# Cross-attention and a soft mixture of experts: operands laid out by the host, whole float32 products, weights stationary for gate and up

## The diff under test

- The host lays out the inputs: x with tokens first, the context transposed and padded, all weights by partition, the three matrices of an expert side by side (one load of 1.5 MB), biases and gains as columns, rows already repeated.
- The first element's keys, the queries, scores, attention output, routing and combine use whole float32 operands in a single product; the values, the second element's keys and down keep halves. A product that lands in a bank is moved by one copy, on ScalarE or VectorE.
- Gate and up hold the weights stationary and move the slots, 128 columns at a time, so the hidden values come out transposed; the biases are added by ScalarE's Gelu and by VectorE's multiply. Only Wd and the hidden values are rounded and split.
- The bias fills, the transposes of the context and of the hidden values, and the matmuls at line 562 are gone. The ring of weights holds five experts.
- A combine product of the second element takes a pair of experts shifted by one. The orders on all engines are new.

```diff
-RING = 3
-PLACES = (0, 1, 2)
+RING = 5
+DOWN_RING = 3
...
-        def project_k(b, i):
-            pe.wait_ge(s_ctxT_lo, DC * (b + 1))
-            pe.wait_ge(s_w_lo[WK], 2)
-            product(take_turn("k", b, i)[:, 0:MP], [ ... ]).then_inc(s_made, 1)
+        def first_keys(c, i):
+            if i == 0:
+                pe.wait_ge(s_ctx_in[c], 16)
+                pe.wait_ge(s_k_in[c], 16)
+            dst = take_turn("k", 0, i) if c == 0 else turn_bank("k", 0, i)
+            mm = pe.matmul(dst[:, 0:MP], w_s[WK][:, c, i * P:i * P + P], cT[0][:, c, :], start=c == 0, stop=c == DC - 1)
...
         def gather_slots(b, u):
-            product(take_turn("s", b, u), [(x2_hi[b][:, toks], x2_lo[b][:, toks], disp_hi[:, columns], disp_lo[:, columns])]
-                    ).then_inc(s_made, 1)
+            pe.matmul(take_turn("s", b, u), x2[:, b, c * P:c * P + P], half_of(disp[:, b, :], half),
+                      start=True, stop=True).then_inc(s_made, 1)
...
         def project_hidden(e, w):
-            pe.matmul(dst, pick[:, e:e + 1].to_broadcast([P, R]), bias_rows[:, w, :], start=True, stop=False)
-            product(dst, [
-                tuple(expert_slots(half, c, e) for half in (sl_hi, sl_lo))
-                + tuple(half[:, at, c * F:c * F + F] for half in (w_hi, w_lo)) for c in range(DC)], first=False
-            ).then_inc((s_gate_t, s_up_t)[w], 1)
+            for f in range(FC):
+                for c in range(DC):
+                    first = w * PIECE + c * F + f * P
+                    mm = pe.matmul(dst[:, f * R:f * R + R], wraw[:, e % RING, first:first + P], expert_slots(c, e),
+                                   start=c == 0, stop=c == DC - 1)
+            mm.then_inc((s_gate_t, s_up_t)[w], 1)
...
-        def transpose_hidden(e):
-            for i in range(FC):
-                mm = pe.transpose(bank(HIDDEN_BANK)[:, i * R:i * R + R], hid[:, e % 2, i * P:i * P + P], ident[:])
...
-        def combine(k):
-            for b in range(B):
-                product(bank(OUT_BANKS[b], N)[:, 0:D], [
-                    (cmb_hi[:, b, k, :], cmb_lo[:, b, k, :], eo_hi[:, k % 2, b, :], eo_lo[:, k % 2, b, :])],
-                    first=False, last=k == EP - 1).then_inc(s_cb_t, 1)
+        def combine(b, k):
+            pe.matmul(bank(OUT_BANKS[b], N)[:, 0:D], cmb[:, b, k, :], eo[:, b, 2 if wrap else k % 2, :],
+                      start=k == 0, stop=k == WRAP).then_inc(s_cb[b], 1)
...
+        for e in range(4, E):
+            project_hidden(e, GATE)
+            project_hidden(e, UP)
+            down(e - 1)
+            combine((e - 3) % 2, (e - 3) // 2)
...
         def hidden_gate(e):
-            act.activation(gate[:, e % 2, :], bank(GATE_UP_BANKS[GATE]), ACT.Gelu).then_inc(s_gelu, 1)
+            for f in range(FC):
+                done = act.activation(gate[:, e % 2, f, :], bank(GATE_UP_BANKS[GATE])[:, f * R:f * R + R], ACT.Gelu,
+                                      bias=bias_of(e, GATE, f))
```

More of the change, by code:

```diff
@@ L72, in build @@
[L72 to L78, removed]
+        build(nc, stack, x, ctxT, Wq, Wk, Wv, Wo, rows, cols_in, slot_embeds, experts, bd, out)
+def build(nc, stack, x, ctxT, Wq, Wk, Wv, Wo, rows, cols_in, slot_embeds, experts, bd, out):
@@ L80, in sem, with pair_of_sems, at @@
     def sem(name):
         return stack.enter_context(nc.semaphore(name))
+    def pair_of_sems(name):
+        return [sem(f"{name}{b}") for b in range(B)]
+    def at(name, shape, offset, dtype=F32):
+        return nc.alloc_sbuf_tensor_at(name, shape, dtype, offset=SBUF_START + offset)
     ps = stack.enter_context(nc.psum_tensor("banks", [P, 8, 512], F32))
[L88 to L96, removed]
@@ L133, in both @@
[L133 to L143, removed]
@@ L152, in build @@
[L152 to L171, removed]
@@ new lines, in own @@
+    def own(name, shape, dtype=F32):
+        n = 4
+        for s in shape[1:]:
+            n *= s
+        return at(name, shape, room(n), dtype)
+    weights_at = room(RING * PLACE)
+    wraw = at("weights_raw", [P, RING, 3 * PIECE], weights_at)
+    down_at = room(DOWN_RING * 2 * PIECE * 4)
+    wd = at("down_halves", [P, DOWN_RING, 2, PIECE], down_at, F32R)
+    slots_at = room(DC * B * ES * 4)
+    slots = at("slots", [P, DC, EP, 2 * B, S], slots_at)
+    hidden_at = room(16384)
+    gate, hid = at("gate", [P, 2, FC, R], hidden_at), at("hidden", [P, 2, FC, R], hidden_at + 4096)
@@ new lines, in build, with place @@
+    h_hi = at("hidden_hi", [P, 2, FC, R], hidden_at + 8192, F32R)
+    h_lo = at("hidden_lo", [P, 2, FC, R], hidden_at + 12288, F32R)
+    def place(i):
+        return weights_at + i * PLACE
+    Wq_s = at("Wq_s", [P, DC, INNER], place(0))
+    w_s = [at(f"w{w}_raw", [P, DC, INNER], place(0) + 4096 * (w + 1)) for w in range(2)]
+    se_in = at("se_in", [P, ST, D], place(1))
+    Wo_s = at("Wo_s", [P, IC, D], place(1) + 8192)
+    cT = [at(f"ctxT{b}", [P, DC, MP], place(2) + b * DC * MP * 4) for b in range(B)]
@@ new lines, in build @@
+    x_in = at("x_in", [N, B, D], disp_at + ES * 4)
+    eo = own("expert_out", [P, B, 3, D])
+    acc = own("acc", [N, B, D])
+    x2 = own("x2", [N, B, D])
+    x2T = own("x2T", [P, B, DC, N])
+    res = own("res", [N, D])
+    row_in = own("row_in", [N, 3, D])
+    bd_in = own("bd_in", [E, D])
+    cs = own("comb_sumT", [E, B, N])
+    comb_by_expert = own("comb_by_expert", [N, B, E])
+    ident = own("ident", [P, P])
+    col_in = own("col_in", [P, COLS])
+    gain = own("gain", [P, 2 * DC])
@@ L271, in bank, with turn, bank_of, moved @@
+    GATE_UP_BANKS, DOWN_BANKS, OUT_BANKS, SUMS_BANK = (0, 1), (4, 5), (6, 7), 2
+    def turn(*product):
+        return [t[:3] for t in TURNS].index(product) + 1
+    def bank_of(product):
+        return TURNS[turn(*product) - 1][3]
+    def moved(*product):
+        if product in ACT_MOVES:
+            return s_act_moved, ACT_MOVES.index(product) + 1
+        return s_dve_moved, DVE_MOVES.index(product) + 1
     def bank(i, rows=P):
         return ps[0:rows, i]
-    def turn(*product):
-        return TURNS.index(product) + 1
@@ L278, in bank_of, with probs_at @@
-    def bank_of(product):
-        return LAST_BANKS[product[2]] if product[0] == "c" else TURN_BANKS[turn(*product) % 3]
-    def turn_before(*product):
-        same = [turn(*other) for other in TURNS[:turn(*product) - 1] if bank_of(other) == bank_of(product)]
-        return max(same, default=0)
     def turn_bank(*product, rows=P):
         return bank(bank_of(product), rows)
-    def slot_columns(half, b, u):
+    def probs_at(b, half):
+        return pT[2 * b + half if (b, half) != (1, 1) else 0]
@@ L303, in x2T_in, with pair_of, eo_at @@
-    def x2T_in(b):
-        return bank(ATTN_OUT_BANKS[b])[:, D:D + DC * N]
-    def embedding_columns(half, u):
-        return slot_columns(half, B - 1, u)
-    def se_quarter(i):
-        return cols(shared, i % 2 * 512, 512)
+        first = (b + e) % 2 * S
+        return slice(first, first + S)
+    def pair_of(e, b):
+        return e // 2 if b == 0 else (e + E - 1) % E // 2
+    def eo_at(e, b):
+        k = pair_of(e, b)
+        return eo[rows_of(e, b), b, 2 if b == 1 and k == WRAP else k % 2, :]
@@ L377, in _, with product @@
     def _(pe):
-        def product(dst, terms, first=True, last=True, shared_bank=False):
+        def product(dst, terms):
             end = len(terms) - 1
             for i, (l_hi, l_lo, r_hi, r_lo) in enumerate(terms):
-                pe.matmul(dst, l_hi, r_hi, start=first and i == 0, stop=False, skip_group_check=shared_bank)
-                pe.matmul(dst, l_hi, r_lo, start=False, stop=False, skip_group_check=shared_bank)
-                mm = pe.matmul(dst, l_lo, r_hi, start=False, stop=last and i == end, skip_group_check=shared_bank)
+                pe.matmul(dst, l_hi, r_hi, start=i == 0, stop=False)
+                pe.matmul(dst, l_hi, r_lo, start=False, stop=False)
+                mm = pe.matmul(dst, l_lo, r_hi, start=False, stop=i == end)
@@ L385, in product @@
             return mm
-        pe.wait_ge(s_ident, 2)
         def take_turn(*product):
-            need(pe, s_split, turn_before(*product))
+            same = [t[:3] for t in TURNS[:turn(*product) - 1] if t[3] == bank_of(product)]
+            if same:
+                pe.wait_ge(*moved(*same[-1]))
             return turn_bank(*product)
-        def transpose_embeddings(i):
-            pe.wait_ge(s_se_n, ST // 2 * (i // 2 + 1))
-            if i == 0:
-                pe.wait_ge(s_xT_lo, 1)
-            if i == 1:
-                pe.wait_ge(s_exp, H)
-            need(pe, s_seT_full, i - 1)
-            c, half = i % 2, i // 2
-            for t in range(4):
-                mm = pe.transpose(bank(SE_BANKS[i % 2])[:, t * P:t * P + P],
-                                  se_in[:, 4 * half + t, c * P:c * P + P], ident[:])
-            mm.then_inc(s_seT, 1)
@@ L462, in project_q, with scores @@
             mm.then_inc(s_made, 1)
+        def scores(b, pair):
```

(235 more changed lines are left out.)

1436 lines of the change are left out of this document (550 added, 886 removed), and 16 rows, old and new, of tables (ACT_MOVES, DVE_MOVES, TURNS).

## What the kernel has to compute

```python
x = x + xattn(layernorm(x), ctx, Wq, Wk, Wv, Wo, bo)        # 8 heads of 64, 112 queries, 375 keys, width 256
x = x + ffn(layernorm(x), ...)

def ffn(x):                                                  # E, S, F = 16 experts, 64 slots each, width 512
    x = layernorm(x, norm_g, norm_b)
    se = layernorm(slot_embeds, slot_g, slot_b) * scale
    logits = einsum('bnd,esd->bnes', x, se)
    dispatch = softmax(logits, axis=1)
    combine = softmax(logits.reshape(b, n, -1), axis=-1)
    slots = einsum('bnd,bnes->besd', x, dispatch)
    gate = gelu(einsum('besd,edf->besf', slots, Wg) + bg)
    up = einsum('besd,edf->besf', slots, Wu) + bu
    eout = einsum('besf,efo->beso', gate * up, Wd) + bd
    return einsum('bns,bso->bno', combine, eout)
```

## Baseline

| | before |
|---|---|
| time, median of 3 runs | 203.06 us (202.41 to 203.28) |
| profiled execution, span of its slowest core | 201.8 us |
| spans of the 8 cores | 198.3 to 201.8 us |
| TensorE busy | 173.3 us (86%) |
| VectorE, ScalarE, GpSimd busy | 136.9, 133.7, 110.0 us |
| TensorE's share of the chain that ended last | 64% |
| moved by DMA | 30.27 MB |
| first product of an expert | at 103.05 us |

### Its profile

The page is one execution under the profiler, slowest core; times in us unless marked ns, Lnnn a source line. Parts: engine busy times, 40 slices in busy tenths (PEclk is TensorE's granted clock), DMA queues, the critical chain, the costliest instruction groups (busy, mean ns, idle before and its releaser), DMA issues.

```text
span 201.8 us, 3707 instructions; the slowest of 8 cores (198.3 to 201.8 us)
## 1 busy us (share of the span) xinstructions
PE 173.3 (86%) x1000; PEld 147.5 (73%) x1000; DVE 136.9 (68%) x238; ACT 133.7 (66%) x262; POOL 110.0 (55%) x107
## 2 busy tenths in 40 slices
PE   3159999993997966998889999999999999999942
PEld 3159977773897864674567888898888889898831
DVE  0061598774837845687986999967979887796433
ACT  0084537885839426678979698958988887886330
POOL 5047769999992536753435055561666666367100
PEclk9999999997579999699999999999999998999996
DMA  4379886003500196333330456779788899700001
GB/s 115 110 198 235 153 224 200 3 3 123 188 0 0 27 359 244 104 107 104 104 103 1 121 197 223 231 258 304 246 305 285 274 271 262 265 0 0 0 3 45
DMA packets 21543, 30.27 MB, mean 150 GB/s; under 512 B 1722, under 2 KB 12250, under 8 KB 21524
## 3 DMA queue, kind: packets, MB, share of 16 engines
q1 hardware_dynamic: 21252, 29.51, 47.6%
q10 hardware_dynamic: 272, 0.52, 1.0%
HBM read 29.80 MB, written 0.23 MB: 149 GB/s over the span
## 4 chain that ended last, share of the span: by engine, by line
PE 64%; POOL 9%; DVE 9%; issue 7%; ACT 5%; DMA 4%; ACTq 0%; DVEq 0%; POOLq 0%
PE banks L382 17%; PE banks L384 16%; PE banks L383 16%; DMA shared<-in_ctx 4%; POOL weights_raw L1397 4%; PE banks L636 4%; PE banks L648 4%; ACT weights_hi L716 2%; DVE weights_lo L979 2%; PE banks L481 2%; POOL weights_raw L1408 1%; PE banks L440 1%; PE banks L532 1%; POOL weights_lo L1373 1%; DVE shared L1134 1%
## 5 line engine op out<-in xcount | busy, mean ns | idle before, releaser
L1368 POOL TENSOR_TENSOR weights_lo<-weights_raw,weights_hi 128x512 fp32r<-128x512 f32 x44 | 65.0, 1498 | 57.0 <-ACT weights_hi L716 57.0
L716 ACT ACTIVATE weights_hi<-weights_raw 128x1024 fp32r<-128x1024 f32 (+1 forms) x53 | 53.6, 1038 | 2.9 <-PE banks L384 2.5
L979 DVE TENSOR_TENSOR keys_values_lo<-banks,keys_values_hi 64x256 fp32r<-64x256 f32 (+4 forms) x64 | 33.3, 531 | 25.2 <-ACT keys_values_hi L716 24.4
L716 ACT ACTIVATE keys_values_hi<-banks 64x256 fp32r<-64x256 f32 (+4 forms) x64 | 29.2, 469 | 28.9 <-PE banks L384 22.9
L979 DVE TENSOR_TENSOR weights_lo<-weights_raw,weights_hi 128x1024 fp32r<-128x1024 f32 (+1 forms) x27 | 35.8, 1326 | 1.7 <-ACT weights_hi L716 1.7
L384 PE MATMUL banks<-weights_hi,slots_lo 128*128 128x512 f32 x64 | 25.4, 397 | 0.0
L383 PE MATMUL banks<-weights_lo,slots_hi 128*128 128x512 f32 x64 | 25.4, 397 | 0.0
L382 PE MATMUL banks<-weights_hi,slots_hi 128*128 128x512 f32 x64 | 25.3, 396 | 0.0
L382 PE MATMUL banks<-weights_hi,keys_values_hi 128*128 128x256 f32 (+1 forms) x76 | 22.7, 298 | 1.7 <-DVE keys_values_lo L979 1.7
L384 PE MATMUL banks<-weights_hi,keys_values_lo 128*128 128x256 f32 (+1 forms) x76 | 22.2, 293 | 0.0
L383 PE MATMUL banks<-weights_lo,keys_values_hi 128*128 128x256 f32 (+1 forms) x76 | 22.1, 291 | 0.0
(11 more groups left out here) (163 smaller groups left out, 378.4 us busy)
## 6 DMA issues: line engine op xcount, KB each, us to landing
weights_raw<-in_L_ffn_Wg SPq DMA_DIRECT2D x16, 512.0 KB, 6.3
weights_raw<-in_L_ffn_Wu SPq DMA_DIRECT2D x16, 512.0 KB, 6.8
weights_raw<-in_L_ffn_Wd SPq DMA_DIRECT2D x16, 512.0 KB, 6.1
weights_raw<-in_L_ffn_slot_embeds SPq DMA_DIRECT2D x1, 1024.0 KB, 11.6
weights_raw<-in_L_xattn_Wk ACTq DMA_DIRECT2D x1, 512.0 KB, 7.8
weights_raw<-in_L_xattn_Wq SPq DMA_DIRECT2D x1, 512.0 KB, 5.5
weights_raw<-in_L_xattn_Wv SPq DMA_DIRECT2D x1, 512.0 KB, 7.0
weights_raw<-in_L_xattn_Wo SPq DMA_DIRECT2D x1, 512.0 KB, 9.5
```

The source lines that it names most:

```text
L716: return act.activation(dst, src, ACT.Copy, **kw)
L979: return dve.tensor_tensor(dst, src, raw(hi), ALU.subtract)
L1368: done = pool.tensor_tensor(w_lo[:, at, part], wraw[:, at, part], raw(w_hi[:, at, part]), ALU.subtract)
```

## Timing with the edit

Change in run time: -12.8%.

The kernel after took 176.85 us (median of 4 runs, 175.46 to 177.41) against 202.74 us: a ratio of 0.8719, 95% interval 0.8678 to 0.8759. In the profiled execution the spans of its cores run from 171.1 to 173.9 us, all at a granted clock of 0.988 or more.

The account below looks back on a forecast made before the run. The prediction took TensorE to bound the expert stage, with the gain lying ahead of it in chains of waits; 2 + 3 + 5 + 4 = 14 us, from 203 to 189 us, between 179 and 202.

Parts of the forecast that it names:

- the start: Ahead of the first products: loading the context transposed saves about 4 us, less about 1 for wider products on slow clock.
- attention: From 40 to 80 us: shorter moves without halves return about 10 us, against 7 of extra product time; net 5.
- routing: About 80 to 103 us: one copy each in place of passed halves saves about 4 us.
- the experts: Expert stage: loses about 2 us, gets back about 4 from combine transposes moved ahead and a shorter tail.
- the price: Expert products: a whole float32 product takes 0.23 us for 128 columns, 0.46 for 256; gate and up 3.7 us.
- The strongest rival: Sixteen small expert products: weight loads stay unhidden, 0.1 us each, 26 in all, about 215 us; slower given 0.11.

Follow-up runs that it names:

- the last experiment: The kernel after with GpSimd normalising all eight embedding tiles before the first probabilities, as in the kernel before; 183.16 us, ratio 0.9058.

## Review

### Why the prediction was right on the direction and wrong on the size

The forecast was 189 us, between 179 and 202; the kernel took 176.85. It counted 3 us at the start, 5 in attention, 4 in routing and 2 among the experts, 14 in all. Like for like, the profiled executions have 6.9, 11.2, 5.6 and 4.2, which is 27.9 (core 6 before, core 2 after). For this the first expert's gate products, which the kernel before makes ahead of 103.05 us (98.85 to 100.55), are counted with the experts: without that, routing and experts read 7.3 and 2.5.

**The main cause of the measured outcome.** Ahead of the experts TensorE starts 6.9 us earlier and then hardly stops. Between its first product of the keys and 103.05 us before, 77.65 us after, it stood idle for 11.7 us before and 2.4 after; the granted clock was 0.92 up to the logits and 0.94 behind them, and is 1.00 in both. With fourteen products gone that were made only to keep TensorE busy (3.2 us), that more than accounts for the 25.4 us of the front; the rest of its work grew by about 2 us. What removed the idle time was tested from several sides. With only GpSimd's order put back so that the embeddings come before the probabilities, the kernel after took 183.16 us, 6.3 more. With each move of routing made twice it took 181.83, 5.0 more. With each move of attention made twice it took 178.63, 1.8 more. The context laid out by the host, alone in the kernel before, gave 2.1 us. These are not shares of one sum: each was tried alone.

**The experts: the price was right, the sum was not.** The forecast priced a whole float32 product at four times a rounded one per column, 0.23 us for 128 columns, from the transposes' pace. It measures 0.223 against 0.118 for a rounded product of 256 columns, 3.8 times per column. The Trainium skill (FP8 and Floating Point Precision, TensorE Precision Notes) gives true FP32 four passes; the trace agrees. Gate and up cost 3.57 us per expert (forecast 3.7), combine 0.43 (forecast 0.46). But the sum was 2 us lost to dearer experts and 4 won by transposes moved ahead and a shorter tail. Nothing was lost: the steady expert takes 5.44 us against 5.45 in the kernel before at full clock, and against 5.58 with the two experts that ran at 0.86 (about 2 us over sixteen, an estimate). And less was won: the eight transposes moved ahead are 0.77 us, and from the last expert's hidden values to the end it is 10.4 us (163.51 to 173.9) against 11.9 (189.93 to 201.8). The total of 4.2 against 2 is off in both of its terms.

**The strongest rival, weight loads left unhidden (215 us): did not occur.** The thirty-two records of an expert's gate and up follow each other in 3.57 us, 0.112 each, with nothing between them.

**The start: mis-sized.** Loading the context transposed was to save 4 us, less 1 for slow first products. In the kernel before the layout alone moves the first keys by 1.6 us, as TensorE then stands 5.07 us for the lower half of Wk. The other 5.2 go with the rest of the new start; its first keys take whole operands, Wk comes in two loads, and the statistics of x, behind which GpSimd made that lower half, no longer stand before them. No run has any of these alone. The forecast named the rounding and the lower halves, but gave the gain to the layout. The first four whole keys took 1.34 us each (5.36 us for their eight records), about double their later pace; this falls behind the start, and the kernel before loses about as much there (its first products of 376 columns take 0.31 us, later ones 0.17).

**Attention: the step that failed.** The forecast took 10 us for waits and clock, took 7 us back for dearer products, and with a wait or two more came to 5. The waits and the clock gave about what was forecast (idle 6.8 to 0.6 us; clock 0.92 to 1.00, up to 4.8 us), but the 7 us of extra product time are not there. The attended values became cheaper: four heads took 2.1 us in eighteen rounded products, between these two rows of the kernel before,

```profile
59.20 0.37 PE L382 MATMUL banks<-weights_hi,keys_values_hi 125*128 125x224 f32 x1
...
61.31 1.03 PE L481 MATMUL banks<-ident,weights_raw 112*125 112x112 f32 x8
```

and take 1.30 in twelve whole ones, because each head moves only its own 112 columns in half of the array, and no half of the result is thrown away. With them made by pairs again, and their results moved in two pieces, the kernel took 179.96 us, 3.1 more. Scores went from 0.70 to 0.82 us a pair of heads, 1.0 in all; the queries from 2.76 to 3.26; the output from 1.5 to 1.74 per batch element; the first keys from 6.7 to 8.4. Six transposes of the second context, about 0.6 us, are gone. All this nets to about nothing. The Trainium skill (TensorEngine Tiling, When to Use Tiling) has a stationary operand of 64 columns fit two to the array. The trace agrees: a head's product of 112 columns takes 0.108 us, where four passes at the experts' pace would take 0.195 (112/128 of 0.223, an estimate).

**Routing: mis-sized, 4 against 5.6 us.** That its chain runs through the moves is shown: with each made twice 5.0 us come back, and the added copies stand in the chain. The forecast counted one copy for each pair of halves. It left out the products made only to keep TensorE busy (3.2 us), some of which stood in the chain, and the clock of 0.94. It also left out what goes the other way: a whole logits product of 512 columns takes 0.915 us against 0.70 for its three rounded ones, 1.7 us over eight. And the 1.71 us that it had for a normalisation was the longest of four (0.63 to 1.70).

**What stays open.** How much of attention's gain is order and how much fewer operations, and how the 5.2 us at the start divide. In the kernel after, order alone is worth 6.3 us and doubled moves 1.8. In the kernel before, taking 2.36 us of GpSimd's work off one wait made it 1.6 us slower (204.29 against 202.72): TensorE's wait of 3.11 us until 49.5 shrank to 0.76, and another of 2.75 us appeared at 63.0 with the clock down behind it. So one changed order is not enough there; no run put the whole new order on the old halves.

### What to carry to other kernels

Price a product from what the array does with it: passes per column, the columns that are kept, and whether two small ones fit side by side; a whole float32 product costs more per column than three rounded ones (0.915 against 0.70 us at 512 columns), and was cheaper in attention only where half of the rounded ones' result had been thrown away. Count a stall of TensorE with the slow clock behind it: 3.9 us of waiting cost 6.3 us at the end. Before two stages are compared, see that both kernels have done the same work at the moment that divides them: here one expert's gate stood on the wrong side of it. And when a forecast removes several waits in a row, size the whole stretch by what TensorE's own work then takes, not wait by wait, since removing one alone may only move it.

### What was unexpected of the hardware

In the kernel after with the embeddings first on GpSimd, TensorE stood for 3.9 us; behind that its transposes ran at half pace, the 1.2 GHz level (2.83 us for twelve, against 1.49), and the clock was back at full about 6 us after they began. After 3.11 us of idle the kernel before showed the same until 58.4 us, nearly 9 us. With 0.76 us idle at that place it held 2.4 GHz. The Trainium skill (TensorE: Matmul & The Clock Gate, What's actually happening) names these two levels; the product paces in the trace, 0.21 and 0.11 us for 224 rounded columns, agree.

The granted clock does not show every slow stretch. It reads 1.00 over the first products of both kernels, though they go at about half their later pace: 0.31 us for 376 rounded columns from 15.00 to 19 us before, against 0.17 later, and 1.34 us for a whole product after.

Nor were those two levels all that it read. On the profiled core of the kernel before it was 0.81 from about 164 to 173 us, while TensorE was busy without a gap, and products of 512 columns took 0.26 us, not 0.23. In the window from 115 to 186 us cores 0 to 3 read 1.00 and cores 4 to 7 read 0.96 to 0.98. The cause is not known.

GpSimd normalised a tile of the embeddings in 1.21 us before (9.68 us for eight, subtract then multiply, 31.26 to 40.9 us) and in 0.54 after (4.30 us for eight in the last experiment, multiply then add with the shift made ahead). VectorE's work beside it is an unlikely reason: the eight took 1.22 to 1.23 us each, though VectorE was now busy and now idle, and GpSimd's multiply of a larger tile of probabilities took about 0.6 us in both kernels. The form of the operation is the likelier one, but was not tried alone.
